# Four later modulations woven between the layers of the first tile, and the second tile turned in pairs

**Profile.** The page is one execution under the profiler, slowest core; times in us unless marked ns, Lnnn a source line. Parts: engine busy times, 40 slices in busy tenths (PEclk is TensorE's granted clock), DMA queues, the critical chain, the costliest instruction groups (busy, mean ns, idle before and its releaser), DMA issues.

```text
span 246.4 us, 3080 instructions; the slowest of 8 cores (245.7 to 246.5 us)
## 1 busy us (share of the span) xinstructions
PE 236.2 (96%) x1194; PEld 192.7 (78%) x1194; DVE 146.7 (60%) x260; ACT 86.1 (35%) x150; POOL 63.5 (26%) x64
## 2 busy tenths in 40 slices
PE   5998998999999999999999999999999999999992
PEld 4756786448888888877799999888888888888891
DVE  4579399658598953684038376527976692235231
ACT  3127685440011554701068833345201125440000
POOL 5115798422200040071038763060020000000000
PEclk9999999999999999999999999999999999999999
DMA  6999999399700444300400450220000004001111
GB/s 105 308 285 316 280 343 317 92 308 304 255 3 0 170 136 161 144 0 0 141 30 3 170 170 3 96 67 21 1 0 0 3 0 170 0 4 41 46 43 51
DMA packets 11844, 28.26 MB, mean 115 GB/s; under 512 B 1090, under 2 KB 2394, under 8 KB 10800
## 3 DMA queue, kind: packets, MB, share of 16 engines
q1 hardware_dynamic: 11216, 26.81, 34.0%
q0 software_dynamic: 512, 1.12, 1.8%
q10 hardware_dynamic: 96, 0.08, 0.1%
HBM read 22.69 MB, written 5.83 MB: 116 GB/s over the span
## 4 chain that ended last, share of the span: by engine, by line
PE 81%; DVE 9%; DMA 3%; ACT 3%; issue 1%; POOL 0%; SPq 0%; DVEq 0%; ACTq 0%
PE ps_o L1080 12%; PE ps_o L1082 12%; PE ps_o L1081 11%; PE ps_h L1069 9%; PE ps_h L1070 9%; PE ps_h L1074 9%; DMA x_sb<-in_x 3%; DVE h_lo L632 2%; PE ps_x L1016 2%; DVE spread L730 2%; PE ps_h L1145 2%; PE ps_o L1159 2%; PE ps_o L1160 2%; PE ps_h L1146 2%; PE ps_o L1161 2%; PE ps_h L1147 2%
## 5 line engine op out<-in xcount | busy, mean ns | idle before, releaser
L632 DVE TENSOR_TENSOR h_lo<-whole,h_hi 128x512 fp32r<-128x512 f32 (+1 forms) x40 | 31.2, 784 | 49.1 <-ACT h_hi L457 49.0
L1080 PE MATMUL ps_o<-w_hi,h_hi 128*128 128x512 f32 (+1 forms) x128 | 50.7, 396 | 0.0
L1082 PE MATMUL ps_o<-w_hi,h_lo 128*128 128x512 f32 (+1 forms) x128 | 49.1, 384 | 0.0
L1081 PE MATMUL ps_o<-w_lo,h_hi 128*128 128x512 f32 (+1 forms) x128 | 49.1, 384 | 0.0
L1069 PE MATMUL ps_h<-y_hi,w_hi 128*128 128x512 f32 x120 | 47.0, 392 | 0.9 <-ACT h_hi L457 0.8
L1070 PE MATMUL ps_h<-y_hi,w_lo 128*128 128x512 f32 x120 | 46.7, 389 | 0.0
L456 ACT ACTIVATE whole<-ps_h,columns 128x512 f32<-128x512 f32 (+1 forms) x40 | 26.1, 652 | 52.9 <-PE ps_h L1074 40.1
L1074 PE MATMUL ps_h<-y_lo,w_hi 128*128 128x512 f32 x120 | 32.1, 389 | 0.0
L435 ACT ACTIVATE y_hi<-ps_x 128x512 fp32r<-128x512 f32 (+1 forms) x16 | 8.8, 552 | 60.6 <-DVE ps_x L615 47.6
L1082 PEld LDWEIGHTS ps_o<-w_hi,h_lo 128*128 128x128 f32 x128 | 24.1, 188 | 5.0
L1080 PEld LDWEIGHTS ps_o<-w_hi,h_hi 128*128 128x128 f32 x128 | 24.1, 188 | 4.7 <-issue 0.2
(11 more groups left out here) (154 smaller groups left out, 332.2 us busy)
## 6 DMA issues: line engine op xcount, KB each, us to landing
raw<-in_L_cond_ff_w SPq DMA_DIRECT2D x3, 1024.0 KB, 17.4
x_sb<-in_x SPq DMA_DIRECT2D x3, 1024.0 KB, 6.0
out<-x_sb SPq DMA_DIRECT2D x3, 1024.0 KB, 3.9
early<-in_L_cond_ffada_w SPq DMA_DIRECT2D x4, 512.0 KB, 10.4
raw<-in_L_cond_ada_w SPq DMA_DIRECT2D x2, 1024.0 KB, 14.5
raw<-in_L_cond_ssm_w SPq DMA_DIRECT2D x2, 1024.0 KB, 13.3
raw<-in_L_cond_bwd_w SPq DMA_DIRECT2D x2, 1024.0 KB, 9.6
x_sb<-in_x SPq DMA_DIRECT2D x2, 512.0 KB, 7.7
```

What stands on the lines that cost most here:

```text
L632: nc.vector.tensor_tensor(h_lo[:, m, 0:width], whole[:, m % 2, 0:width], h_hi[:, m, 0:width].bitcast(F32), ALU.subtract).then_inc(pipe.h_l ...
L1080: nc.tensor.matmul(to, hi, w2_hi[:, m, part], start=(m == 0), stop=False)
L1081: nc.tensor.matmul(to, hi, w2_lo[:, m, part], start=False, stop=False)
L1082: return nc.tensor.matmul(to, lo, w2_hi[:, m, part], start=False, stop=(m == M - 1))
```

**Timings so far.**

- median of 3 runs: 250.02 us
- profiled execution, its own time: 250.0 us
- its span (slowest core; cores 245.7 to 246.5): 246.4 us
- granted TensorE clock, by core: 0.994 to 1.000
- PE busy: 236.2 us (96%)
- DVE busy: 146.7 us (60%)
- ACT busy: 86.1 us (35%)
- POOL busy: 63.5 us (26%)
- chain that ended last, by engine: PE 81%, DVE 9%, DMA 3%, ACT 3%
- chain, line of the copies into `spread` (L730): 2%

**Task.**

```python
def _L0_cond_ref(x, t, mask, ...):                    # x (32, 512, 512), t (32, 512)
    m = mask[:, :, None]
    emb = silu(t) @ ada_w + ada_b                     # 3 thirds of (32, 512)
    shift, scale, gate_msa = jnp.split(emb, 3, axis=1)
    norm = _layernorm(x) * (1.0 + scale[:, None]) + shift[:, None]
    norm = jnp.where(m, norm, 0.0)
    fwd = gelu(norm @ ssm_w1 + ssm_b1) @ ssm_w2 + ssm_b2
    bwd = ...                                         # the same with bwd_w1, bwd_w2
    x = x + gate_msa[:, None] * jnp.where(m, fwd + bwd, 0.0)
    ff_ada = silu(t) @ ffada_w + ffada_b
    shift_mlp, scale_mlp, gate_mlp = jnp.split(ff_ada, 3, axis=1)
    ff_norm = _layernorm(x) * (1.0 + scale_mlp[:, None]) + shift_mlp[:, None]
    h = gelu_tanh(ff_norm @ ff_w1 + ff_b1)            # 512 -> 1024
    return x + gate_mlp[:, None] * (h @ ff_w2 + ff_b2)
```

**Change tried.** The tables come in steps. Each strip bank is filled after steps 4 to 7 of layer1 of tile 0; VectorE sums it with its rows into SBUF and cuts it into two rounded pieces, in `between_0` after steps 4 to 7; TensorE spreads each as two rounded products: tables 0 and 1 after steps 6 and 7 of layer1, tables 2 and 3 after steps 1 and 2 of layer2. Tile 1 is turned two chunks at a time, after steps 4 and 6 of layer2 (before: one each after 3, 4, 5 and 6). `spread` becomes float32r and is filled by one copy from `pick` instead of four from `ident`; `pick` by one reduction instead of four copies; the 1.0 of the scale column is added in `keep`. The path for over 288 masked tokens, which this input does not take, changes too and is left out here.

```diff
-            for k in range(K):
-                rows = slice(B * k, B * k + B)
-                nc.vector.tensor_copy(pick[rows, :], ident[rows, rows]).then_inc(pick_ready, 1)
+            nc.vector.tensor_reduce(pick[:, :], ident.rearrange("p (k b) -> p b k", k=K), AX.X, ALU.add
+                                    ).then_inc(pick_ready, 1)
...
-            def add_parts(i, bank, rows):
-
-                nc.vector.tensor_tensor(whole[:, i % 2, :], bank[:, :], rows, ALU.add).then_inc(parts_ready, 1)
-
+            def cut_parts(i):
+                dve.wait_ge(rows_in, 4 * DMA)
+                dve.wait_ge(parts_done, 3 + i)
+                nc.vector.tensor_tensor(tables[i], third_banks[i][:, :], tables[i], ALU.add).then_inc(parts_summed, 1)
+                dve.wait_ge(tok_ready, 1)
+                if i >= RING:
+                    dve.wait_ge(mods_done, i - RING + 1)
+                dve.wait_ge(parts_summed, i + 1)
+                nc.vector.tensor_copy(part_hi[i], tables[i]).then_inc(parts_hi_ready, 1)
+                dve.wait_ge(parts_hi_ready, i + 1)
+                nc.vector.tensor_tensor(part_lo[i], tables[i], part_hi[i].bitcast(F32), ALU.subtract
+                                        ).then_inc(parts_cut, 1)
...
                 if m == 2:
-                    for k in range(K):
-                        rows = slice(B * k, B * k + B)
-                        nc.vector.tensor_copy(
-                            spread[rows, :].rearrange("p (b q) -> p b q", q=PER),
-                            ident[rows, rows].rearrange("p (b o) -> p b o", o=1).to_broadcast([B, B, PER])
-                        ).then_inc(spread_ready, 1)
+                    dve.wait_ge(pick_ready, 1)
+                    nc.vector.tensor_copy(spread[:, :].rearrange("p (b q) -> p b q", q=PER),
+                                          pick[:, :].rearrange("p (b o) -> p b o", o=1).to_broadcast([P, B, PER])
+                                          ).then_inc(spread_ready, 1)
+
+                if m >= 4:
+                    cut_parts(m - 4)
...
-            dve.wait_ge(rows_in, 4 * DMA)
-            dve.wait_ge(b.h_lo_ready, M)
-            for i in range(4):
-                dve.wait_ge(parts_done, 3 + i)
-                if i >= 2:
-                    dve.wait_ge(mods_done, i - 1)
-                add_parts(i, third_banks[i], tables[i])
...
-            def layer2(pipe, s, turn, turn_after=TURN_AFTER):
+            def layer2(pipe, s, turn, turn_after=TURN_AFTER, between=lambda m: None):
...
+                    between(m)
                     if m in turn_after:
                         turn(turn_after.index(m))
...
-            first_steps()
-            layer1(b, 0, find_slots, range(2, M))
...
             def later_table(i):
                 if i == 0:
-                    pe.wait_ge(spread_ready, K)
-                pe.wait_ge(parts_ready, 5 + i)
-                spread_parts(i, third_banks[i][:, :]).then_inc(mods_done, 1)
-
-            later_strips(0)
-            later_strips(1)
-            pe.wait_ge(tok_ready, 1)
-            later_strips(2)
-            later_table(0)
-            later_strips(3)
-            later_table(1)
-            later_table(2)
-            later_table(3)
+                    pe.wait_ge(spread_ready, 1)
+                pe.wait_ge(parts_cut, i + 1)
+                nc.tensor.matmul(third_banks[i][:, :], spread[:, :], part_hi[i], start=True, stop=False)
+                nc.tensor.matmul(third_banks[i][:, :], spread[:, :], part_lo[i], start=False, stop=True
+                                 ).then_inc(mods_done, 1)
+
+            def modulations(m):
+                if m == 4:
+                    pe.wait_ge(b.y_lo_ready, K)
+                    later_strips(0)
+                if m == 5:
+                    later_strips(1)
+                if m == 6:
+                    pe.wait_ge(tok_ready, 1)
+                    later_strips(2)
+                    later_table(0)
+                if m == 7:
+                    later_table(1)
+                    later_strips(3)
+
+            first_steps()
+            layer1(b, 0, modulations, range(2, M))
             pe.wait_ge(tables_ready, 2)
 
-            def turn_after_tables(k):
-                if k == 0:
-                    pe.wait_ge(tables_ready, 4)
-                turn_chunk(b, 1, k)
-
-            layer2(b, 0, turn_after_tables, LATE_TURN_AFTER)
+            def tables_and_turns(m):
+                if m in (1, 2):
+                    later_table(m + 1)
+                if m in (4, 6):
+                    if m == 4:
+                        pe.wait_ge(tables_ready, 4)
+                    turn_chunk(b, 1, m - 4)
+                    turn_chunk(b, 1, m - 3)
+
+            layer2(b, 0, None, (), tables_and_turns)
             layer1(b, 1)
```

More of the change, by code:

```diff
@@ L87, in build @@
         cond_sb, silu_sb = whole[0:B, 0, :], whole[0:B, 1, :]
-        siluT, spread, pick = sb("siluT", [P, K, B]), sb("spread", [P, P]), sb("pick", [P, B])
+        siluT, spread, pick = sb("siluT", [P, K, B]), sb("spread", [P, P], F32R), sb("pick", [P, B])
         ident = sb("ident", [P, P])[:, :]
@@ L152, in build @@
         so_copied, so_turned = sem("so_copied"), sem("so_turned")
+        parts_summed, parts_hi_ready, parts_cut = sem("parts_summed"), sem("parts_hi_ready"), sem("parts_cut")
         pick_ready, spread_ready, parts_done, parts_ready = (
@@ L229, in build @@
         third_banks = [ps_o[0], ps_o[1], ps_x[0], ps_x[1]]
+        part_hi = [ring_hi[:, i % RING, :] for i in range(4)]
+        part_lo = [ring_lo[:, i % RING, :] for i in range(4)]
         @block.sync
@@ L328, in _ @@
                         if r:
-                            sp.wait_ge(again_lo, 2 * M)
+                            sp.wait_ge(again_lo, (2 + M))
                         sp.dma_start(raw[:, i, :, :], w1_columns(w) if i < 2 else w2_rows(w)).then_inc(again_raw, DMA)
@@ L473, in _ @@
             cut_w1(3)
-            act.wait_ge(columns_ready, 2)
+            act.wait_ge(columns_ready, 1)
             def cut_weights(m):
@@ L694, in _ @@
             nc.vector.tensor_copy(columns[:, :], ps_h[0][:, 0:2 * M + 2 * K]).then_inc(columns_ready, 1)
-            dve.wait_ge(columns_ready, 1)
-            nc.vector.tensor_scalar(scale_col, scale_col, 1.0, None, ALU.add).then_inc(columns_ready, 1)
             find_3()
-            def add_parts(i, bank, rows):
-                nc.vector.tensor_tensor(whole[:, i % 2, :], bank[:, :], rows, ALU.add).then_inc(parts_ready, 1)
-            def keep(i, table, bank, bias, first, end):
+            def cut_parts(i):
[10 more added lines that the diff above has]
+                                        ).then_inc(parts_cut, 1)
@@ L704, in keep @@
+            def keep(i, table, bank, bias, plus, first, end):
                 dve.wait_ge(first_done, i + 1)
                 bias = bias[:, first:end].rearrange("p (k o) -> p k o", o=1).to_broadcast([P, end - first, B])
-                nc.vector.tensor_tensor(table[:, first:end, :], bias,
-                                        bank[:, B * first:B * end].rearrange("p (k b) -> p k b", b=B), ALU.add
-                                        ).then_inc(kept, 1)
+                nc.vector.scalar_tensor_tensor(out=table[:, first:end, :], in0=bias, scalar=plus,
+                                               in1=bank[:, B * first:B * end].rearrange("p (k b) -> p k b", b=B),
+                                               op0=ALU.add, op1=ALU.add).then_inc(kept, 1)
@@ L709, in keep @@
                 dve.wait_ge(kept, i + 1)
-            dve.wait_ge(columns_ready, 2)
-            keep(0, scaleT, ps_o[K - 1], scale_col, 0, K)
+            dve.wait_ge(columns_ready, 1)
+            keep(0, scaleT, ps_o[K - 1], scale_col, 1.0, 0, K)
             for k in range(K - 1):
                 modulate(b, 0, k, ps_o[k], scaleT[:, k, :])
-            keep(1, shiftT, ps_h[1], shift_col, 0, 1)
+            keep(1, shiftT, ps_h[1], shift_col, 0.0, 0, 1)
             add_shift(b, 0, 0, ps_o[0], shiftT[:, 0, :])
-            keep(2, shiftT, ps_x[1], shift_col, 1, K)
+            keep(2, shiftT, ps_x[1], shift_col, 0.0, 1, K)
@@ L884, in _ @@
                 for r in range(2):
-                    for m in range(M):
-                        dve.wait_ge(again_hi, 2 * M * r + m + 1)
-                        nc.vector.tensor_tensor(w1_cut(w1_lo, m), raw_w1(m), w1_cut(w1_hi, m).bitcast(F32),
+                    for i in range(2):
+                        half = slice(D * i, D * i + D)
+                        dve.wait_ge(again_hi, 2 * M * r + HALF * (i + 1))
+                        nc.vector.tensor_tensor(w1_lo[:, :, half], raw[:, i, :, :], w1_hi[:, :, half].bitcast(F32),
                                                 ALU.subtract).then_inc(again_lo, 1)
@@ L907, in _ @@
                         low_hidden(g_, s)
+                        if r:
```

(14 more changed lines are left out.)

**Forecast.** The prediction took TensorE, 96% busy, to set the end. Net savings of 2.7 us against 2.6 us of standing in layer1 of tile 1 gave about -0.1 us: 249.9 us, range 247.8 to 251.4.

**After the run.** The edit hardly moved the run time (+0.37%).

The changed kernel took 251.07 us in the median of 20 runs, the kernel before 250.15 us in the median of 20 beside them. The ratio is 1.0037 with a 95% interval of 1.0025 to 1.005: slower by about 0.9 us, clear of the measurement and within 1%. (One run of the changed kernel, at 278.94 us, had a whole die at a lower clock throughout, and two of the kernel before took 281 us; the ratio leaves them out.)

What follows compares the result with a forecast made beforehand.

Steps and rivals of the forecast that it cites:

- 2.6 us of stall: Layer1 of tile 1: TensorE reaches the last y_hi in about 11.4 us, VectorE needs 14.0, so TensorE stands about 2.6 us.
- 0.2 us of saved switches: Turns of tile 1 in layer2: turning chunks in pairs instead of singly was to save 0.2 us.
- -2.7 + 2.6: Whole sum: net -2.7 us from the other terms plus 2.6 us of TensorE standing in layer1 of tile 1.
- the gain inside the span, -2.7 us: TensorE's net after table savings, shorter waits, paired turns, earlier start and an added 1.2 us wait: -2.7 us.
- four tables save 2.4 us: Tables of tile 0: float32 spreads of about 1.1 us become two rounded products of 0.46 us, saving 2.4 us.
- The uncovered wait for two table copies: Start of layer2: it must wait for ScalarE's last hidden step and two table copies, adding about 1.2 us.
- about -0.1 us: Forecast change of the whole kernel's time: -2.7 us and +2.6 us nearly cancel.
- The forecast for a kernel without the stall, 247.4 us: If TensorE did not have to stand in layer1 of tile 1, the time was to be 247.4 us.
- The strongest rival of the prediction: `cut_parts` on VectorE, slowed beside GpSimd, delays h_lo and both early tables by 2 us, for 252 us; no separate chance.

**Why the prediction was wrong.**

**The main cause of the outcome: turning tile 1 in pairs.** It was forecast to cost 2.4 us net (2.6 us of stall less 0.2 us of saved switches) and it costs 3.4 to 3.7 us: with the pairs alone the kernel before took 253.85 us instead of 250.16, and with everything but the pairs it took 247.70 us. 247.70 plus 3.4 is the measured 251.07. The pairs turn a gain of 2.5 us into a loss of 0.9.

**The stall was forecast and came.** The prediction held that the first pair is turned one step later, that VectorE needs its unchanged 14.0 us to the last y_hi, and that TensorE would stand 2.6 us. In the trace after it stands 0.43 + 1.93 = 2.36 us, and the 14.0 us recurred (65.68 to 79.70). With one long VectorE addition moved behind the last y_lo, the wait of 1.93 us fell to 0.5 us, which shows that VectorE's order carries it. One reading in this step was off: TensorE wanted the last y_hi 0.2 us after it was ready (78.69 to 78.89 in the kernel before) and not 0.35.

```profile
78.89 0.39 PE L1069 MATMUL ps_h<-y_hi,w_hi 128*128 128x512 f32 x1
```

**The step that failed: the sum ended with the stall.** "-2.7 + 2.6" held nothing for what TensorE does after standing still. In the changed kernel 3 to 6 cores of each run had a lower mean clock; in the profiled execution they go from 2.4 to 1.2 GHz within about 1 us of the end of the wait, for some 3 us (0.43 us per matmul instead of 0.23), and the time is that of the slowest core. With the wait filled by idle matmuls, every core kept its clock and the kernel took 249.80 us, 1.4 us less, though the last y_hi was as late. The Trainium skill, "TensorE: Matmul & The Clock Gate", section "What's actually happening", says that the throttled state is the default and activity releases it; the filled stall agrees, ten runs without a low core against at least three low cores in each of 19. The Trainium skill, "TensorE: Matmul & The Clock Gate", section "HAM oscillation — how this bites in real kernels", describes waits of about 3 to 5 us between bursts of matmuls that bring the slow clock back; here 1.93 us was enough on some cores, so the measured wait is shorter than those of that example.

**The other term that failed: the gain inside the span, -2.7 us.** On the slowest core layer1 of tile 1 starts at 76.30 us of the span instead of 77.53, so the gain there is 1.23 us, or 1.66 with the 0.43 us that was counted as stall. The term that was too large is "four tables save 2.4 us". It set the length of a float32 spread (1.1 us, a row that overlaps the next one) against two rounded products from start to start (0.46 us). From start to start the float32 spreads cost 1.03, 0.96 (50.80 to 51.76) and 1.58 us for the last two, 3.6 us in all; before:

```profile
48.77 1.10 PE L971 MATMUL ps_o<-whole,spread 128*128 128x512 f32 x2 [0.25 <-DVE whole L701]
49.80 1.06 PE L965 MATMUL ps_x<-raw,siluT 128*32 128x512 f32 x8
...
51.76 2.14 PE L971 MATMUL ps_x<-whole,spread 128*128 128x512 f32 x4
53.34 0.80 PE L1080 MATMUL ps_o<-w_hi,h_hi 128*128 128x512 f32 x1
```

After the change the four cost 0.57, 0.54, 0.45 and 0.46 us from start to start, 2.0 us in all (the first two from the rows below), so they save 1.6 us and not 2.4. The rows also show a set of woven strips and the start of layer2:

```profile
36.26 1.06 PE L971 MATMUL ps_o<-x_sb,siluT 128*32 128x512 f32 x8
37.25 0.50 PE L1071 MATMUL ps_h<-y_hi,w_hi 128*128 128x512 f32 x1
37.59 0.39 PE L1072 MATMUL ps_h<-y_hi,w_lo 128*128 128x512 f32 x1
...
45.14 0.50 PE L1114 MATMUL ps_o<-ring_hi,spread 128*128 128x512 f32 x1
45.48 0.39 PE L1115 MATMUL ps_o<-ring_lo,spread 128*128 128x512 f32 x1
45.71 0.39 PE L1071 MATMUL ps_h<-y_hi,w_hi 128*128 128x512 f32 x1
...
48.46 0.39 PE L1114 MATMUL ps_o<-ring_hi,spread 128*128 128x512 f32 x1
48.68 0.39 PE L1115 MATMUL ps_o<-ring_lo,spread 128*128 128x512 f32 x1
49.00 1.06 PE L971 MATMUL ps_x<-raw,siluT 128*32 128x512 f32 x8
...
51.04 0.50 PE L1082 MATMUL ps_o<-w_hi,h_hi 128*128 128x512 f32 x1 [0.97 <-ACT table_a L492]
```

Standing between the products of layer1, a set of strips costs 37.59 - 36.26 - 0.23 = 1.10 us, against about 0.88 us from one set to the next when they stand in a row (45.74 to 46.63 before). For the two sets that stand so, that is 0.4 us for which the sum had no term. The uncovered wait for two table copies came as forecast, 0.97 us against 1.2. On some cores the first strips also wait 0.2 to 1.9 us for their weights, which weighs on the slowest. With single turns the longest spans were 245.0 to 246.0 us against about 246.9 before, a gain of 1.0 us where it counts. Measured by the time, as much comes without any weaving: with the one copy, the one reduction and the constant folded in, alone, the kernel took 248.10 us beside 250.76.

**A gain that no row of the trace holds: 1.5 us outside the span.** The time stood 3.2 to 3.5 us above the longest span before and 1.8 to 1.9 us after, and the prediction took that distance for fixed. Without this the changed kernel would have been slower by about 2.4 us. Changing nothing but instructions in a path that is never entered took the kernel from 250.76 to 249.13 us. The three small VectorE edits alone removed most of the same distance, so the two effects do not add up, and what the 1.5 us are stays open. The Trainium skill, "Runtime: NRT & Kernel Launch", section "Instruction fetch mechanics", says that a taken branch whose target is outside the fetched pages stalls for a fetch; each engine here branches over that path at its end, which would fit, but no run here shows it. The profiles list the same 11 and 9 packets in the two instruction queues for every one of these kernels.

**The forecast of "about -0.1 us" was near by luck, by parts that cancel.** Apart from the pairs the sum had -2.5 us, and the longest spans fell by 1.0; the pairs without the low clock cost 2.1 us where 2.4 was forecast; the low clock added 1.4 us; outside the span 1.5 us went. -1.0 - 1.5 + 2.1 + 1.4 is +1.0, about the measured +0.9; the 2.1 is the filled stall's 249.80 less 247.70. The forecast for a kernel without the stall, 247.4 us, was near the 247.70 us measured with single turns for the same reason: 1.5 us of that gain lay outside the span.

**The strongest rival of the prediction did not come.** It held that cutting the tables into rounded pieces on VectorE, beside GpSimd, would delay h_lo and the early tables and cost TensorE 2 us. VectorE was delayed, but TensorE waited for no h_lo or h_hi and for no cut part in tile 0. The Trainium skill, "SBUF — State Buffer", section "Who interferes with whom", says that a VectorE instruction with two inputs in SBUF contends with a GpSimd instruction that reads SBUF. The trace after agrees: h_lo, with both inputs in SBUF, takes 1.78 us while GpSimd cuts weights and 0.68 us after that, and the sum of a strip bank in PSUM with its rows takes 0.68 us beside the same work of GpSimd.

```profile
33.85 12.66 POOL L380 TENSOR_TENSOR w_lo<-raw,w_hi 128x512 fp32r<-128x512 f32 x8
...
39.01 0.68 DVE L703 TENSOR_TENSOR table_b<-ps_o,table_b 128x512 f32<-128x512 f32 x1
...
42.14 1.78 DVE L636 TENSOR_TENSOR h_lo<-whole,h_hi 128x512 fp32r<-128x512 f32 x1
...
46.97 0.68 DVE L636 TENSOR_TENSOR h_lo<-whole,h_hi 128x512 fp32r<-128x512 f32 x1
```

**What to carry to other kernels.**

A piece of work handed to a saturated chain (here four chunks through VectorE, 14 us) must be handed over as early as before; bundling it saves the switches (about 0.1 us each) and costs a whole step at the start of the chain. A wait of TensorE can cost more than its length, by a stretch at half clock on the slowest core: here 2.1 + 1.4 us. Not every wait does: those of 0.8 to 1.0 us in tile 0 of these kernels were followed by no low clock. Compare prices in one measure: the length of a row and the distance from one start to the next differ (here 1.1 and 0.8 to 1.0 us for the same spread). When parts of a change can be timed apart, time them apart: three small edits beside the main idea gave all of the gain that could be measured.

**What the runs showed of the hardware.**

- Waits of 0.43 and 1.93 us, ending 6.7 us apart, were followed by 1.2 GHz on 3 to 6 of 8 cores, differently in each of 19 runs; with idle matmuls that left 0.58 us of the second wait, on none of 80 spans. A wait of 1.95 us, 15 us after the one before it, was followed by it too, on the one core of that execution that had it.
- Waits of 0.82 us (the kernel before) and of 0.86 and 0.97 us (single turns) were followed by no low clock on any core of the profiled runs.
- Dense matmuls on all 8 cores kept a mean granted clock of 0.994 or more in the profiled run before.
- The distance between the time and the longest span isn't a constant of the chip: 3.2 to 3.5 us and 1.8 to 2.1 us in kernels that differ in instructions that never run, or in a handful of small VectorE instructions.
- Four strips of 32 columns side by side cost 0.88 us in a row and 1.10 us between full matmuls.
- A float32 product of 128 x 512 took 0.8 to 1.0 us from start to start, the same product as two rounded ones 0.45 to 0.57 us.
- A 128 x 512 subtraction on VectorE with both inputs in SBUF took 1.78 us beside GpSimd's work on SBUF and 0.68 us without; an addition with one input in PSUM took 0.68 us beside it.
